# Channel sums of five layer norms split in two bf16 parts, on eight cores

## The chip, the cores and the metric

The kernel runs on the 8 cores of one Trainium2 chip. Each core computes one of the 8 sequences of the batch, and all cores run the same program on their own data; the weights are the same for all. The metric is the device time of the slowest core in microseconds. A core has a matrix engine (TensorE, in the profile PE), a vector engine (VectorE, DVE), an activation engine (ScalarE, ACT), a general engine (GpSimd, POOL) and a queue that only starts transfers (SyncE, SP).

## What is computed

```python
x = hidden_states                                  # (8, 2048, 2048) f32
h = layernorm(x)
proj, gate = h @ in_proj_w.T, sigmoid(h @ gate_proj_w.T)        # 4096 channels
X  = silu(causal_conv4(proj) + conv_b)
dt = softplus(einsum(X, dt_w) + dt_b)              # per head of 64 channels
s_t = exp(-dt * exp(A_log)) * s_{t-1} + dt * Bp * X             # scan over 2048 tokens
y  = (Cp * s + Dp * X) * gate
x  = x + layernorm(y @ out_proj_w.T)
g, u = silu(layernorm(x) @ fp8(gate_w) * gate_scale), layernorm(x) @ fp8(up_w) * up_scale
x  = x + layernorm((g * u) @ fp8(down_w) * down_scale)          # 6144 inner
layernorm(x) = (x - mean) / sqrt(var + 1e-5), over the 2048 channels
```

## The kernel before

Channels lie on the 128 partitions and tokens along the free dimension. The 2048 tokens are worked in two halves of 1024 (`TH`), each half in two parts of 512 columns (`TS`). The 2048 channels of x are 16 chunks (`NDC`) of 128, the inner 4096 are 32 chunks, the 6144 of the second block are 48.

The order of the work is written out by hand, engine by engine, and the engines wait for each other by counting semaphores. For TensorE it is: stage B of half 0 (input and gate products, convolution and scan on the other engines), stage C of half 0 (output product), B and C of half 1, stage D of half 0 (gate and up products), E of half 0 (down product), D of half 1, E of half 1. A product of one 128-channel chunk by 1024 tokens goes through `gemm` (L471): 32 matmuls of 128x512 for 16 input chunks.

A layer norm over channels is a sum over chunks and over partitions. VectorE adds the 16 chunks (`sums`, L1028 to L1035) into `acc_s` (values) and `acc_q` (squares, from ScalarE's L804), both f32 of 128x1024. Then TensorE adds over the partitions, by a matmul with a 128x128 matrix of 1/2048: the "totals". ScalarE and VectorE turn the totals in PSUM into the reciprocal deviation `r` and the product of mean and `r` (`mean_rstd`, L1011 and L1013). Each such norm of half the tokens is called an event:

- LN_X1: norm of x, half 1, taken during stage C of half 0, behind product d = 6. Wide: totals of both 512-column parts at once (`totals_wide`, L589 and L592).
- LN_A0: norm of the output product of half 0, wide, in the first pair of stage B of half 1.
- LN_X2_0: norm of the sum of x and that, half 0. VectorE makes that sum (`residual`, L1175 to L1182) during stage C of half 1 from x loaded again (`xr`, 256 KB each, from the SP queue). Its totals stand behind product d = 9.
- LN_A1 and LN_X2_1: the same two for half 1, in stage D of half 0. Split: the totals of columns 0 to 511 and 512 to 1023 stand at i = 10 and 12, and at i = 30 and 32 (`totals_split`, L606 and L608).
- LN_F0: norm of the down product of half 0, split, at i = 1 and 3 of stage D of half 1.
- LN_F1A and LN_F1B: the same for half 1, in 768 and 256 columns, in stage E.

In stage D VectorE evicts one of the products of each i (`fuse_mul`, L1204); in stage C ScalarE evicts each product (L897). All TensorE work goes through one queue in order, as does the work of each other engine. POOL starts the weight loads; those of stage C (`wC`) are 1 MB each.

The buffer `sqb` holds the squares of a chunk. `r_b` and `mr_b` hold `r` and its product with the mean, as bf16 of 128x1024.

Of the kernel before, what the change touches and what calls it, by code (L numbers as in the profile page):

```python
# [9 lines left out]
BF16 = mybir.dt.bfloat16  # L10
# [11 lines left out]
TH = 1024  # L22
TS = 512
NH = 2
EPS = 1e-5
NEV = 15
# [5 lines left out]
PART = (0, 1, 2, 3, 5, 7, 9, 10)  # L32
LN_X1, LN_A0, LN_X2_0, LN_A1, LN_X2_1, LN_F0, LN_F1A, LN_F1B = range(8)
# [9 lines left out]

FIN_V = (9, 11, 13, 15)
FIN_S = (0, 1, 2, 3, 4, 5, 6, 7, 8, 10, 12, 14)


ITEM_B = (0, 48)
# [12 lines left out]
def build_nc():  # L61
# [18 lines left out]
    with st:  # L80
        def sem(nm):
            return S_(nc.semaphore(nm))
# [30 lines left out]
        s_sq = sem("s_sq")  # L113
        v_as = sem("v_as")
        v_aq = sem("v_aq")
        t_tot = sem("t_tot")
        s_m = sem("s_m")
        v_m = sem("v_m")
# [38 lines left out]
        LNB = CONST + 3712  # L157
        W = LNB + 8192
        T = W + 24576
# [5 lines left out]
        def at(nm, off, n, dt):  # L165
            return nc.alloc_sbuf_tensor_at(nm, [128, n], dt, offset=off)
# [12 lines left out]
        ones_bf = at("ones_bf", CONST + 2784, 128, BF16)  # L179
        ones_f = at("ones_f", CONST + 3040, 128, F32)  # L180
# [41 lines left out]
        acc_s = at("acc_s", T, TH, F32)  # L222
        acc_q = at("acc_q", T + 4096, TH, F32)
        sqb = at("sqb", T + 8192, TH, F32)
        xf = at("xf", RC, 4 * TH, F32)
        rA = at("rA", RC + 16384, TH, BF16)
        mrA = at("mrA", RC + 18432, TH, BF16)
# [12 lines left out]
        P = [S_(nc.psum_tensor(f"P{j}", [128, TH], F32)) for j in range(4)]  # L240
# [4 lines left out]
        def tok(buf, j):  # L245
            return buf[:, j * TH:(j + 1) * TH]

        def sub512(buf, j):
            return buf[:, j * TS:(j + 1) * TS]

        def fin_bank(d):
            c = (d // 3 % 2) * TS
            return P[(2, 0, 1)[d % 3]][:, c:c + PASS[1][1]]
# [8 lines left out]
        def of_pass(buf, p, d=0):  # L262

            c = d * TH + PASS[p][0]
            return buf[:, c:c + PASS[p][1]]
# [102 lines left out]
        def sync_program(y):  # L368
# [84 lines left out]
            for d in range(NDC):  # L453
                if d in FIN_V:
                    y.wait_ge(v_fin, 3 * 2 * NDC + FIN_V.index(d) + 1)
                else:
                    y.wait_ge(s_fin, FIN_S.index(d) + 1)
                y.dma_start(out_h[d * 128:(d + 1) * 128, TH + 768:2 * TH],
# [8 lines left out]
        def tensor_program(t):  # L467
# [118 lines left out]
            def totals(part, pm, pq, subs, p0):  # L586

                for j, sub in enumerate(subs):
                    t.matmul(pm[:, (p0 + j) * TS:(p0 + j + 1) * TS], ones_f[:, :],  # L589
                             sub512(acc_s, sub), start=True, stop=True)  # L590
                for j, sub in enumerate(subs):
                    q = t.matmul(pq[:, (p0 + j) * TS:(p0 + j + 1) * TS], ones_f[:, :],  # L592
                                 sub512(acc_q, sub), start=True, stop=True)
                q.then_inc(t_tot, 1)

            def totals_wide(ev):
                t.wait_ge(v_as, NEV * (ev + 1))
                t.wait_ge(v_aq, NEV * (ev + 1))
                totals(PART[ev], P[2], P[3], (0, 1), 0)

            def totals_split(ev, sub):
                t.wait_ge(v_as, NEV * (ev + 1))
                t.wait_ge(v_aq, NEV * (ev + 1))
                if sub == 1:
                    t.wait_ge(v_m, 2 * (PART[ev] + 1))
                t.matmul(P[3][:, 0:TS], ones_f[:, :], sub512(acc_s, sub),  # L606
                         start=True, stop=True)
                t.matmul(P[3][:, TS:TH], ones_f[:, :], sub512(acc_q, sub),  # L608
                         start=True, stop=True).then_inc(t_tot, 1)

            def stage_c(h):
                n = ITEM_C[h]
# [35 lines left out]
            def stage_d(h):  # L648
                for i in range(NIC):
# [17 lines left out]
                    if h == 0 and i == 10:  # L667
                        t.wait_ge(v_m, 2 * (PART[LN_X2_0] + 1))
                        totals_split(LN_A1, 0)
# [28 lines left out]
            def x2_mm(d):  # L698
                if d >= 6:
                    if d - 6 in FIN_V:  # L700
                        t.wait_ge(v_fin, 3 * 2 * NDC + FIN_V.index(d - 6) + 1)
                    else:
                        t.wait_ge(s_fin, FIN_S.index(d - 6) + 1)
                t.matmul(fin_bank(d), ident[:, :], of_pass(x2all, 1, d), start=True, stop=False)
# [74 lines left out]
        def scalar_program(s):  # L779
# [182 lines left out]
            def stage_e1():  # L962
                for j in range(2 * NDC):
# [18 lines left out]
                    if j == NDC:  # L982
# [5 lines left out]
                        of_pass(r_b, 1), s_m, v_m)  # L988
                for d in FIN_S:
                    s.wait_ge(t_fin, d + 1)  # L990
# [16 lines left out]
        def vector_program(v):  # L1007
# [8 lines left out]
            def mean_rstd_wide(ev, r, mr):  # L1016
                mean_rstd(PART[ev], P[2][:, :], P[3][:, :], sqb[:, :], acc_q[:, :],
                          r[:, :], mr[:, :], s_m, v_m)
# [5 lines left out]
            def sums(ev, src0, src, d):  # L1024

                n = NEV * ev + d
                if d == 1:
                    v.tensor_add(acc_s[:, :], src0, src).then_inc(v_as, 1)  # L1028
                else:
                    v.wait_ge(v_as, n - 1)  # L1030
                    v.tensor_add(acc_s[:, :], acc_s[:, :], src).then_inc(v_as, 1)  # L1031
                v.wait_ge(s_sq, (NEV + 1) * ev + d + 1)
                if d >= 2:
                    v.wait_ge(v_aq, n - 1)
                v.tensor_add(acc_q[:, :], acc_q[:, :], sqb[:, :]).then_inc(v_aq, 1)  # L1035

            def setup():
                v.memset(ones_bf[:, :], 1.0 / D).then_inc(v_set, 1)
                v.memset(ones_f[:, :], 1.0 / D).then_inc(v_set, 1)
                v.memset(eps[:, :], EPS).then_inc(v_set, 1)  # L1040
                v.wait_ge(s_set, 1)
                v.tensor_scalar_mul(negA[:, :], etmp[:, :], -1.0).then_inc(v_set, 1)
                v.tensor_scalar_mul(BC[:, :], chanv[:, 64:96], 0.5).then_inc(v_set, 1)
                v.wait_ge(v_set, 5)
                v.tensor_mul(BC[:, :], BC[:, :], chanv[:, 32:64]).then_inc(v_set, 1)
                v.tensor_scalar_mul(Dp2[:, :], chanv[:, 96:128], 0.5).then_inc(v_set, 1)
                v.wait_ge(v_set, 7)
# [106 lines left out]
            def stage_c0():  # L1154
                edges()
                for q in range(NDC):
                    v.wait_ge(xf_in[q % 4], 16 * (q // 4 + 1))
                    if q >= 1:
                        sums(LN_X1, tok(xf, 0), tok(xf, q % 4), q)
                mean_rstd_wide(LN_X1, rA, mrA)  # L1160
                for d in range(NDC):
                    j = NDC + d
                    v.wait_ge(xf_in[j % 4], 16 * (j // 4 + 1))
                    v.tensor_mul(tok(tmpA, d % 2), tok(xf, j % 4), rA[:, :]).then_inc(v_ln1, 1)
                    v.wait_ge(v_ln1, 2 * d + 1)
                    v.tensor_sub(tok(ln1, d), tok(tmpA, d % 2), mrA[:, :]).then_inc(v_ln1, 1)
                for q in range(1, NDC):
                    v.wait_ge(s_ev, q + 1)
                    sums(LN_A0, tok(attn_0, 0), tok(attn_0, q), q)
# [22 lines left out]
            def stage_c1():  # L1192
                for d in range(NDC):
                    residual(0, d)
                    if d >= 1:
                        sums(LN_X2_0, tok(attn_0, 0), tok(attn_0, d), d)
                mean_rstd_wide(LN_X2_0, r_b, mr_b)
                for d in range(NDC):
                    norm2(0, d)
# [15 lines left out]
            def stage_d0():  # L1215
                for i in range(NIC):
                    if i == NCC:
                        v.wait_ge(x2_out[0], 16 * NDC)
                    fuse_mul(0, i)
                    if i == 2:  # L1220
                        v.wait_ge(s_ev, 2 * NDC)
                    if 2 <= i <= 9:
                        for q in (2 * (i - 2), 2 * (i - 2) + 1):
                            if q >= 1:
                                sums(LN_A1, tok(attn_1, 0), tok(attn_1, q), q)
                    if i in (11, 13):
                        mean_rstd_split(LN_A1, (i - 11) // 2)
                    if 14 <= i <= 29:
                        d = i - 14
                        residual(1, d)  # L1230
                        if d >= 1:
                            sums(LN_X2_1, tok(attn_1, 0), tok(attn_1, d), d)
                    if i in (31, 33):
                        mean_rstd_split(LN_X2_1, (i - 31) // 2)
                    if i == 34:
                        v.wait_ge(x2_out[1], 16 * NDC)
                    if 34 <= i <= 41:
                        norm2(1, 2 * (i - 34))
                        norm2(1, 2 * (i - 34) + 1)
# [14 lines left out]
            def stage_e0():  # L1254
                for d in range(1, NDC):
                    v.wait_ge(s_ff, d + 1)
                    sums(LN_F0, tok(ff_0, 0), tok(ff_0, d), d)

            def final_1(d):
                final(NDC + d, of_pass(ff_1, 0, d), of_pass(r_b, 0), of_pass(mr_b, 0),  # L1260
# [146 lines left out]
```

## Time and profile before

| | |
|---|---|
| median of 3 runs | 3479.22 us (3477.59 to 3480.35) |
| the profiled execution | 3477.96 us |
| its span, on the slowest core (1) | 3476.4 us |
| spans of the 8 cores | 3464.5 to 3476.4 us |
| mean granted TensorE clock | 0.994 to 0.996 of full |
| TensorE, VectorE, ScalarE, GpSimd busy | 98%, 38%, 25%, 6% |

The span is the time from the first to the last instruction on a core. The granted clock is the share of TensorE's full clock that it was given. A group row of the profile names the line of the kernel, the engine, the operation and the tiles written and read, and then the busy time in us and the mean of one in ns. A wait row names who waited, whose instruction released it, the us in total, the times and the longest. All times inside the execution are us from the start of the span.

### The profile page before, as it was taken

Reading aid. Unit: us, or ns where it says so; the run is one execution under the profiler, and the core shown is the slowest. Engines: PE = TensorE matmul, PEld = TensorE weight load, DVE = VectorE, ACT = ScalarE, POOL = GpSimd, SP = SyncE. Lnnn points to the kernel's source line nnn. Section 1 sums busy time; section 2 is a strip of 40 time slices with the busy share of each in tenths; the row PEclk is TensorE's granted clock in tenths of the full one; section 3 lists DMA queues with packets and bytes.
Section 4 is the critical chain, followed back from the end, with each engine's and each line's share of the span. In section 5 each row is a group of like instructions: output and inputs, shape, how many; then the busy total and the mean of one; then the engine's idle time right before and its main releaser. Section 6 shows DMA issues by size and latency. Waiting matters only on the chain.

```text
span 3476.4 us, 40228 instructions; the slowest of 8 cores (3464.5 to 3476.4 us)
## 1 busy us (share of the span) xinstructions
PE 3406.3 (98%) x16428; PEld 1613.0 (46%) x16428; DVE 1333.3 (38%) x1390; ACT 866.3 (25%) x851; POOL 198.8 (6%) x311
## 2 busy tenths in 40 slices
PE   6999999999999997999999999999999999999999
PEld 2444444444444443444444444444444444446667
DVE  6777675537777755132343220111122200100115
ACT  3555552235555411022111100000110000001112
POOL 0111100001111000000000000000000000000000
PEclk9999999999999998999999999999999999999999
DMA  6444447634333475433565336544356743331116
GB/s 148 73 75 76 76 77 183 157 73 73 73 73 73 79 153 118 57 37 37 83 96 77 37 37 83 78 79 71 35 76 99 125 42 37 37 52 46 55 59 203
DMA packets 72006, 279.66 MB, mean 80 GB/s; under 512 B 8208, under 2 KB 10384, under 8 KB 59536
## 3 DMA queue, kind: packets, MB, share of 16 engines
q0 software_dynamic: 34704, 188.78, 38.6%
q1 hardware_dynamic: 37120, 88.32, 7.8%
q8 instruction: 132, 2.16, 0.2%
q14 instruction: 50, 0.41, 0.0%
HBM read 528.74 MB, written 37.75 MB: 163 GB/s over the span
## 4 chain that ended last, share of the span: by engine, by line
PE 94%; DVE 3%; DMA 2%; issue 1%; ACT 0%; SPq 0%; DVEq 0%; ACTq 0%
PE P L471 82%; PE P L740 9%; DMA xr<-x 2%; PE P L533 1%; DVE tmph L1052 1%; DVE ln L1055 0%; DMA xh<-x 0%; DVE attn L1182 0%; PE P L489 0%; DVE cbuf L1086 0%; DVE acc_q L1035 0%; PE P L589 0%; DVE acc_s L1031 0%; PE P L608 0%; PE P L606 0%
## 5 line engine op out<-in xcount | busy, mean ns | idle before, releaser
L471 PE MATMUL P<-ln,wB 128*128 128x512 bf16 x3968 | 866.9, 379 | 0.4 <-DVE mr_b L1013 0.4
L471 PE MATMUL P<-ln,wD 128*128 128x512 bf16 x3072 | 663.9, 379 | 0.0
L471 PE MATMUL P<-attn,wD 128*128 128x512 bf16 x3072 | 663.5, 379 | 0.0
L471 PEld LDWEIGHTS P<-ln,wB 128*128 128x128 bf16 x3968 | 388.2, 98 | 469.1 <-issue 1.5
L1204 DVE SCALAR_TENSOR_TENSOR fuse<-P,usc_s,gtmp 128x1024 bf16<-128x1024 f32 x96 | 123.2, 1284 | 1061.3 <-PE P L471 1061.3
L471 PEld LDWEIGHTS P<-ln,wD 128*128 128x128 fp8e4 x3072 | 300.6, 98 | 363.8 <-issue 2.3
L471 PEld LDWEIGHTS P<-attn,wD 128*128 128x128 fp8e4 x3072 | 300.6, 98 | 363.1 <-issue 1.1
L471 PE MATMUL P<-comb,wC 128*128 128x512 bf16 x2048 | 446.8, 381 | 7.6 <-ACT attn L897 7.6
L1086 DVE SCALAR_TENSOR_TENSOR cbuf<-P,chanv_s,cbuf 128x1023 f32<-128x1023 f32 (+2 forms) x192 | 246.1, 1282 | 235.5 <-ACT cbuf L849 221.7
L740 PE MATMUL P<-fuse,wE 128*128 128x256 bf16 (+1 forms) x2304 | 333.8, 308 | 0.0
L471 PE MATMUL P<-fuse,wE 128*128 128x512 bf16 x1536 | 331.7, 379 | 0.0
L929 ACT ACTIVATE gtmp<-P,gsc_s 128x1024 bf16<-128x1024 f32 x96 | 107.0, 1114 | 895.7 <-PE P L471 895.7
L471 PEld LDWEIGHTS P<-comb,wC 128*128 128x128 bf16 x2048 | 200.8, 98 | 253.3 <-issue 14.7
L740 PEld LDWEIGHTS P<-fuse,wE 128*128 128x128 fp8e4 x2304 | 225.4, 98 | 108.3
L471 PEld LDWEIGHTS P<-fuse,wE 128*128 128x128 fp8e4 x1536 | 150.3, 98 | 181.2
L804 ACT ACTIVATE sqb<-attn 128x1024 f32<-128x1024 bf16 x60 | 63.3, 1055 | 314.8 <-DVE attn L1182 241.6
L1035 DVE TENSOR_TENSOR acc_q<-acc_q,sqb 128x1024 f32<-128x1024 f32 x90 | 110.3, 1225 | 50.3 <-ACT sqb L804 50.3
L849 ACT ACTIVATE cbuf<-P,chanv_s 128x1024 f32<-128x1024 f32 x64 | 77.0, 1204 | 205.9 <-PE P L471 185.6
L325 POOL DMA_DIRECT2D wD<-wgu x96 | 50.7, 528 | 1306.4 <-PE P L471 1290.4
L1031 DVE TENSOR_TENSOR acc_s<-acc_s,ff 128x1024 f32<-128x1024 f32 x14 | 17.2, 1225 | 255.9 <-ACT ff L957 255.9
L857 ACT ACTIVATE Xb<-cbuf 128x1024 bf16<-128x1024 f32 x64 | 67.4, 1053 | 146.0 <-DVE cbuf L1094 73.8
L57 ACT ACT_TABLE_LOAD x79 | 101.4, 1283 | 2.5 <-PEq L62 1.1
(124 smaller groups left out, 1656.4 us busy)
## 6 DMA issues: line engine op xcount, KB each, us to landing
wB<-wig POOLq DMA_DIRECT2D x64, 1024.0 KB, 9.0
wD<-wgu POOLq DMA_DIRECT2D x96, 512.0 KB, 8.4
wE<-wd POOLq DMA_DIRECT2D x48, 768.0 KB, 5.6
wC<-wo POOLq DMA_DIRECT2D x32, 1024.0 KB, 10.9
xf<-x SPq DMA_DIRECT2D x32, 512.0 KB, 10.2
xr<-x SPq DMA_DIRECT2D x64, 256.0 KB, 6.4
wd<-wE SPq DMA_DIRECT2D x16, 768.0 KB, 3.5
x2scr<-attn SPq DMA_DIRECT2D x32, 256.0 KB, 6.8
```

The source lines that it names most:

```text
L57: return eng.add_instruction(mybir.InstLoadActFuncSet(name=nc.get_next_instruction_name(), act_func_set_id=idx, ins=[], outs=[]))
L325: g.dma_start(wD[n % 3][:, :], wgu_h[i]).then_inc(w_in[n % 3], 16)
L471: mm = t.matmul(ps[:, sub * TS:(sub + 1) * TS], w[:, w0 + k * 128:w0 + (k + 1) * 128], mov[:, k * TH + sub * TS:k * TH + (sub + 1) * TS], ...
L533: mm = t.matmul(P[3][:, sub * TS:(sub + 1) * TS], dtx[:, (cc % 16) * 128:(cc % 16 + 1) * 128], Xb[:, (cc % 4) * TH + sub * TS:(cc % 4) * T ...
L740: mm = t.matmul(bank[:, c:e], wE[n % 3][:, k * 128:(k + 1) * 128], fuse[:, k * TH + c0 + c:k * TH + c0 + e], start=(k == 0), stop=(k == NI ...
L804: s.activation(sqb[:, :], src, AF.Square).then_inc(s_sq, 1)
L849: s.activation(tok(cbuf, cc % 2), P[cc % 2][:, :], AF.Identity, bias=cv(5, cc), scale=cv(9, cc)).then_inc(s_tap, 1)
L857: s.activation(tok(Xb, cc % 4), tok(cbuf, cc % 2), AF.Silu).then_inc(s_X, 1)
L929: s.activation(tok(gtmp, i % 2), P[2 * i % 3][:, :], AF.Silu, scale=gsc[:, i:i + 1]).then_inc(s_si, 1)
L1035: v.tensor_add(acc_q[:, :], acc_q[:, :], sqb[:, :]).then_inc(v_aq, 1)
L1086: v.scalar_tensor_tensor(cbuf[:, c0 + sh:c0 + TH], pj[:, 0:TH - sh], cv(6 + k, cc), cbuf[:, c0 + sh:c0 + TH], ALU.mult, ALU.add).then_inc( ...
L1204: v.scalar_tensor_tensor(tok(fuse, i), P[(2 * i + 1) % 3][:, :], usc[:, i:i + 1], tok(gtmp, i % 2), ALU.mult, ALU.mult).then_inc(v_fu, 1)
```

## The change

For the five events in `TWO_PART` VectorE now splits `acc_s` and `acc_q` into a bf16 part and the bf16 rest (`two_parts`: two casts, two subtractions), and TensorE adds both parts over the partitions with bf16 matmuls, each pair accumulated in PSUM (`totals_two`), where it had one f32 matmul. LN_A0, LN_F1A and LN_F1B stay as they are. The parts of the values lie in `s_two`, at the place of `sqb`; those of the squares in `q_hi` and `q_lo`, at the places of `r_b` and `mr_b`.

```diff
+TWO_PART = (LN_X1, LN_X2_0, LN_A1, LN_X2_1, LN_F0)
...
+        s_two = at("s_two", T + 8192, 2 * TH, BF16)
+        q_hi = at("q_hi", LNB, TH, BF16)
+        q_lo = at("q_lo", LNB + 2048, TH, BF16)
...
+            def totals_two(ev, sub, pm, pq):
+
+                t.wait_ge(v_two, 4 * (TWO_PART.index(ev) + 1))
+                c = sub * TS
+                t.matmul(pm, ones_bf[:, :], s_two[:, 2 * c:2 * c + TS], start=True, stop=False)
+                t.matmul(pm, ones_bf[:, :], s_two[:, 2 * c + TS:2 * c + 2 * TS],
+                         start=False, stop=True)
+                t.matmul(pq, ones_bf[:, :], q_hi[:, c:c + TS], start=True, stop=False)
+                return t.matmul(pq, ones_bf[:, :], q_lo[:, c:c + TS], start=False, stop=True)
+
             def totals_wide(ev):
                 t.wait_ge(v_as, NEV * (ev + 1))
                 t.wait_ge(v_aq, NEV * (ev + 1))
-                totals(PART[ev], P[2], P[3], (0, 1), 0)
+                if ev in TWO_PART:
+                    totals_two(ev, 0, P[2][:, 0:TS], P[3][:, 0:TS])
+                    totals_two(ev, 1, P[2][:, TS:TH], P[3][:, TS:TH]).then_inc(t_tot, 1)
+                else:
+                    totals(PART[ev], P[2], P[3], (0, 1), 0)
...
             def totals_split(ev, sub):
...
-                t.matmul(P[3][:, 0:TS], ones_f[:, :], sub512(acc_s, sub),
-                         start=True, stop=True)
-                t.matmul(P[3][:, TS:TH], ones_f[:, :], sub512(acc_q, sub),
-                         start=True, stop=True).then_inc(t_tot, 1)
+                totals_two(ev, sub, P[3][:, 0:TS], P[3][:, TS:TH]).then_inc(t_tot, 1)
...
+            def two_parts(ev):
+
+                n = 4 * TWO_PART.index(ev)
+                hi = bass.AP(s_two, 0, [[2 * TH, 128], [TH, 2], [1, TS]])
+                lo = bass.AP(s_two, TS, [[2 * TH, 128], [TH, 2], [1, TS]])
+                acc = bass.AP(acc_s, 0, [[TH, 128], [TS, 2], [1, TS]])
+                v.wait_ge(v_as, NEV * (ev + 1))
+                v.wait_ge(v_aq, NEV * (ev + 1))
+                v.tensor_copy(hi, acc).then_inc(v_two, 1)
+                v.tensor_copy(q_hi[:, :], acc_q[:, :]).then_inc(v_two, 1)
+                v.wait_ge(v_two, n + 1)
+                v.tensor_sub(lo, acc, hi).then_inc(v_two, 1)
+                v.wait_ge(v_two, n + 2)
+                v.tensor_sub(q_lo[:, :], acc_q[:, :], q_hi[:, :]).then_inc(v_two, 1)
```

`two_parts` is called by VectorE right behind the last `sums` of its event: before `mean_rstd_wide` for LN_X1 and LN_X2_0, in stage D of half 0 at i = 9 for LN_A1 and i = 29 for LN_X2_1, and at the end of stage E of half 0 for LN_F0.

## Rows read from the trace of the kernel before

**Rows 1.** The page: busy us, share of the span and instructions of each engine.

```profile
PE 3406.3 (98%) x16428; PEld 1613.0 (46%) x16428; DVE 1333.3 (38%) x1390; ACT 866.3 (25%) x851; POOL 198.8 (6%) x311
```

**Rows 2.** Waits of TensorE, core 1: us in total, times, longest.

```profile
PE P L589 <- DVE acc_q L1035: 19.2, 1, 19.2
```

**Rows 3.** The same wait on core 3 and on core 6.

```profile
PE P L589 <- DVE acc_q L1035: 14.5, 1, 14.5
...
PE P L589 <- DVE acc_q L1035: 21.3, 1, 21.3
```

**Rows 4.** Timeline around the totals of LN_X2_0: start us, us, what.

```profile
1365.79 1.23 DVE L1035 TENSOR_TENSOR acc_q<-acc_q,sqb 128x1024 f32<-128x1024 f32 x1
...
1367.16 3.75 PE L589 MATMUL P<-acc_s,ones_f 128*128 128x512 f32 x4 [19.22 <-DVE acc_q L1035]
...
1372.61 27.57 PE L471 MATMUL P<-comb,wC 128*128 128x512 bf16 x127
...
1379.05 0.69 DVE L1188 TENSOR_TENSOR ln<-attn,r_b 128x1024 bf16<-128x1024 bf16 x1
1379.84 0.69 DVE L1190 TENSOR_TENSOR ln<-ln,mr_b 128x1024 bf16<-128x1024 bf16 x1
1380.45 0.68 DVE L1188 TENSOR_TENSOR ln<-attn,r_b 128x1024 bf16<-128x1024 bf16 x1
```

**Rows 5.** Stretches by time: length, busy us of each engine, PEclk, DMA share, GB/s.

```profile
760.00:1260.00 500.00, 499.60 (x2315) 226.35 (x2314) 339.00 (x303) 250.71 (x227) 58.15 (x65) 1.00 0.43 81
...
1480.00:2170.00 690.00, 690.00 (x3183) 312.72 (x3181) 200.23 (x213) 106.46 (x102) 25.86 (x49) 1.00 0.49 61
```

**Rows 6.** Waits of VectorE for xr, 1210 to 1375 us, core 1.

```profile
DVE attn L1182 <- DMA xr<-x: 39.9, 15, 6.9
```

**Rows 7.** Timeline around the totals of LN_X1.

```profile
603.03 1.23 DVE L1035 TENSOR_TENSOR acc_q<-acc_q,sqb 128x1024 f32<-128x1024 f32 x1 [0.19 <-ACT sqb L804]
...
611.22 1.88 PE L589 MATMUL P<-acc_s,ones_f 128*128 128x512 f32 x4
...
614.65 10.52 PE L471 MATMUL P<-comb,wC 128*128 128x512 bf16 x48
```

**Rows 8.** Timeline around the first totals of LN_A1.

```profile
1598.84 1.23 DVE L1035 TENSOR_TENSOR acc_q<-acc_q,sqb 128x1024 f32<-128x1024 f32 x1 [0.18 <-ACT sqb L804]
...
1607.44 1.02 PE L606 MATMUL P<-acc_s,ones_f 128*128 128x512 f32 x2
...
1608.14 0.53 POOL L325 DMA_DIRECT2D wD<-wgu  x1 [13.29 <-PE P L471]
...
1609.15 5.13 PE L471 MATMUL P<-ln,wD 128*128 128x512 bf16 x23
```

**Rows 9.** The stretch of LN_X2_0's totals, columns as in rows 5.

```profile
1367.00:1373.00 6.00, 5.84 (x10) 2.52 (x11) 0.01 (x1) 0.13 (x1) 0.00 (x0) 0.66 0.15 50
```

**Rows 10.** VectorE by line and shape: busy us, mean ns, idle before.

```profile
L1128 DVE TENSOR_TENSOR_SCAN drv<-dkb,carry,drv 128x1024 f32<-128x1024 f32 x32 | 75.3, 2353 | 3.3
...
L1164 DVE TENSOR_TENSOR tmpA<-xf,rA 128x1024 bf16<-128x1024 f32 x16 | 19.6, 1222 | 15.0 <-DMA xf<-x 14.8 <-DVE mrA L1013 0.2
...
L1190 DVE TENSOR_TENSOR ln<-ln,mr_b 128x1024 bf16<-128x1024 bf16 x16 | 11.1, 693 | 1.7
...
L1071 DVE CAST xbf<-xh 128x512 bf16<-128x512 f32 x16 | 6.7, 430 | 3.2 <-PE P L484 3.2
```

**Rows 11.** Timeline around the first totals of LN_X2_1.

```profile
1879.19 1.23 DVE L1035 TENSOR_TENSOR acc_q<-acc_q,sqb 128x1024 f32<-128x1024 f32 x1
...
1887.14 1.02 PE L606 MATMUL P<-acc_s,ones_f 128*128 128x512 f32 x2
```

**Rows 12.** Timeline around the first totals of LN_F0.

```profile
2459.66 1.23 DVE L1035 TENSOR_TENSOR acc_q<-acc_q,sqb 128x1024 f32<-128x1024 f32 x1
2471.07 1.28 DVE L1204 SCALAR_TENSOR_TENSOR fuse<-P,usc_s,gtmp 128x1024 bf16<-128x1024 f32 x1 [10.18 <-PE P L471]
2484.54 1.02 PE L606 MATMUL P<-acc_s,ones_f 128*128 128x512 f32 x2
```

More of the change, by code:

```diff
@@ L115, in build_nc @@
         v_aq = sem("v_aq")
+        v_two = sem("v_two")
         t_tot = sem("t_tot")
@@ L1159, in stage_c0 @@
                         sums(LN_X1, tok(xf, 0), tok(xf, q % 4), q)
+                two_parts(LN_X1)
                 mean_rstd_wide(LN_X1, rA, mrA)
@@ L1196, in stage_c1 @@
                         sums(LN_X2_0, tok(attn_0, 0), tok(attn_0, d), d)
+                two_parts(LN_X2_0)
                 mean_rstd_wide(LN_X2_0, r_b, mr_b)
@@ L1225, in stage_d0 @@
                                 sums(LN_A1, tok(attn_1, 0), tok(attn_1, q), q)
+                        if i == 9:
+                            two_parts(LN_A1)
                     if i in (11, 13):
@@ L1232, in stage_d0 @@
                             sums(LN_X2_1, tok(attn_1, 0), tok(attn_1, d), d)
+                        if i == 29:
+                            two_parts(LN_X2_1)
                     if i in (31, 33):
@@ L1257, in stage_e0 @@
                     sums(LN_F0, tok(ff_0, 0), tok(ff_0, d), d)
+                two_parts(LN_F0)
             def final_1(d):
```

## The prediction, made before the changed kernel was run

> **What bounds the kernel now.** I began with the page's busy table [rows 1]: TensorE is busy 98% of the span, VectorE 38%. So the question for each edit is only whether it shortens TensorE's own work, or lengthens one of the few waits in it. The waits of TensorE [rows 2] show that one of them is large: 19.2 us before L589, released by VectorE's acc_q (L1035). I then asked the same of the other cores: each has this single wait, between 14.5 us (core 3) and 21.3 us (core 6) [rows 3]. The timeline [rows 4] puts it in stage C of half 1, after d = 9: it is the total of LN_X2_0. The stretches by stage [rows 5] show the rest: TensorE has work for 499.60 of 500 us in stage B of half 1, and for all of 690 us in stage D of half 0. Whatever TensorE saves there, the end comes earlier by as much.
>
> Why the 19.2 us? The waits of VectorE in that stretch tell: 39.9 us of them are for loads of xr, in 15 waits [rows 6]. VectorE's residual and sums of 16 chunks end at 1367.02 us [rows 4]. The program has the totals behind the tenth product, in order, and TensorE is there 19 us too soon. So here an operation put on VectorE between the last sum and the total is added to the end at full length.
>
> **What is removed and added on TensorE.** Five events lose four f32 totals of 512 columns each: 20 in all. Two events are wide (LN_X1, LN_X2_0), three split in two halves (LN_A1, LN_X2_1, LN_F0). Each f32 matmul shows as two records. At the full clock the wide event of LN_X1 runs from 611.22 us to the next product at 614.65: 3.43 us for four [rows 7]. A half of LN_A1 runs from 1607.44 to 1609.15: 1.71 us for two, the same 0.857 us for each [rows 8]. In place come 40 bf16 matmuls of 128x512. The products around give their pace: 127 end-to-end records in 27.57 us [rows 4], which is 0.216 us with the last one's tail left out (a record lasts 0.379 us, as they overlap). Four totals become eight such: 1.73 us. Each event so saves 3.43 - 1.73 = 1.70 us, and five save 8.5 us.
>
> At LN_X2_0 the records start 0.85 us apart at first, since TensorE comes out of its wait with the lower granted clock (0.66 of full over 1367 to 1373 us, that is partly at 1.2 GHz) [rows 9]. From 1367.16 to 1372.61 the four totals take 5.45 us against 3.43, so the low clock costs 2.0 us. I take it that this is paid in the new kernel too, partly by the products behind the shorter totals, and that the saving in work stays 1.70 us. Should a longer gap cost more, the nearest row bounds it by one more such loss, 2.0 us: the sum below would be -2.8 in place of -4.8. The Trainium skill (TensorE: Matmul & The Clock Gate, section on HAM oscillation) says that a long enough idle gap makes TensorE start cold, at half its clock, once for each gap. By that rule the gap, cold already, buys no second loss when it grows, and the sum is -4.8; the trace agrees as far as a 19.2 us gap shows this one loss.
>
> **What is added on VectorE.** For each event two casts f32 to bf16 of 128x1024 and two subtractions of f32 and bf16 with bf16 out. No cast of this size is in the trace. The cast of 128x512 takes 0.43 us, so twice the columns at most 0.86, and the fast bf16 subtraction takes 0.69 for 1024 columns [rows 10]: I take 0.69 for the cast. The subtraction with an f32 operand is as L1164, 1.22 us [rows 10]. Back to back an instruction's start follows the last one's by 0.08 us less than the record lasts: L1190 lasts 0.69, and the next starts after 0.61 [rows 4]; for 1.22 I take 1.14. The sub waits in the routine are for the copy before last or the one before, with another instruction between, so they are met. From the last sum's end: 0.09 for its semaphore (my estimate, from the 0.10 between dependent steps such as 1379.05 + 0.69 and 1379.84), 0.61 + 0.61 + 1.14, and 1.23 for the last with its end: 3.68 us. Bounds: all four at the fast pace gives 0.09 + 3 x 0.61 + 0.69 = 2.6 us; all four at the slow one, 0.09 + 3 x 1.14 + 1.23 = 4.7 us. The extra wait of TensorE for v_two replaces the one for v_aq as the last to be met, and I add nothing for it (0.14 us from the last sum's end to L589's start, before as after).
>
> The Trainium skill (Advanced Engine Details and Errata, Mode Summary) says that VectorE's two-port modes share a port with GpSimd and that the two block each other. A fast f32 cast would be such a mode. GpSimd's DMA issue lasts 0.53 us [rows 8], so by the rule a collision would make the 3.68 us some 4.2 and the gain 0.5 us less. The trace has none in this place: GpSimd's next issue waits for TensorE.
>
> **Where it lies on the path, where not.** LN_X2_0: on the path at its full 3.68 us, on every core. Net there: +3.68 - 1.70 = +2.0 us. Queued behind are mean_rstd and norm2 of half 0 on VectorE, 16 chunks of about 1.4 us; TensorE still has six products of stage C, each of 64 matmuls at 0.216 us (13.8 us), so these aren't late.
>
> LN_X1: the last sum ends at 604.26, TensorE comes at 611.22 [rows 7]: 6.96 us of cover, 3.3 left over. LN_A1: 1600.07 against 1607.44, 7.4 us [rows 8]. LN_X2_1: 1880.42 against 1887.14, 6.7 us [rows 11]. LN_F0: the sum ends at 2460.89 against 2484.54, 23.7 us, and VectorE's next eviction starts at 2471.07 after 10.18 us idle [rows 12]. In the split events VectorE's next task on TensorE's path is the eviction by L1204 of the product just ahead of the totals, so it has about the same cover. If that cover were gone, the cost would be the excess alone. No DMA is moved. The transfers that wait for v_x2 are issued after the residual's own increments, ahead of the split. The parts lie in sqb, r_b and mr_b, whose readers are done by then, so I see no new wait for a buffer.
>
> Does LN_X1's saving survive the 19.2 us wait? That wait ends by a chain that starts when VectorE leaves stage B, and stage B is paced by TensorE (499.60 of 500). So it moves along.
>
> **Sum.** 5 x 1.70 = 8.5 us less, 3.68 more: -4.8 us, with the bounds -5.9 and -3.8. The profiled execution took 3477.96 us (span 3476.4 and 1.6 around it), so 3473.1; it is 1.26 us below the median of 3479.22. Against the median: **3474.4 us**, 0.14% less. A change of 0.2%, 7 us, is about what a measurement of this kernel can tell from none; so the forecast is "no change", on the fast side.
>
> **Rivals.**
> - *The wait takes nothing more (faster).* The wait at LN_X2_0 hangs on when xr lands: between cores the wait differs by 6.8 us [rows 3], with the same instructions on each. If the loads fall better by as much as the split takes, the whole 8.5 us shows: 3479.2 - 8.5 = 3470.7. For it: that spread. Against: nothing in the change moves these loads against each other, and three runs lie within 2.8 us. To pass 7 us it needs 2.2 us of luck on the slowest core.
> - *The split is slow and its cover is gone (slower).* Should the casts or subtractions run at the pace of the scan (2.35 us, L1128 [rows 10]), four make 9.5 us. At LN_X2_0 that is 9.5, at LN_X1 9.5 - 7.0 = 2.5, at LN_A1 2.1, at LN_X2_1 2.8: 16.9 - 8.5 = +8.4 us, 3487.6. With s for the split the sum is 4s - 7.0 - 7.4 - 6.7 - 8.5: it is zero at s = 7.4 us and passes +7 at 9.2. Against: the rows of casts and of subtractions show 1.23 or less.
> - *The xr chain gets worse (slower).* Stage C of half 1 now begins 1.7 us earlier. Should one more load of xr fall behind a load of wC then, it costs up to 6.9 us, the longest wait for xr [rows 6]: -4.8 + 6.9 = +2.1 us, 3481.3. Against: both kinds of load move with TensorE and VectorE alike, and the last of them is issued before the split starts. It stays within 0.2%.
> - *The totals save nothing.* If TensorE's pace here were set by something else than passes, such as the gap in weight loads, eight matmuls would take the 3.43 us: +3.7 us, 3482.9. Against: the products load weights for each matmul at 0.216 us.
>
> **Chances.** Forecast 0.68; nothing more at the wait, or luck of its size, 0.17; slow split 0.03; worse xr chain 0.08; no saving 0.04. The forecast's own range with the spread of runs (1.5 us each way) is 3471 to 3477.5. Faster by over 0.2% (below 3472.3) takes the lucky rival and a sliver of the forecast: 0.19. Slower by over 0.2% (above 3486.2): the slow split and a bad combination of the others, 0.05. Within: 0.76. The range for 8 in 10: from 3469, a little below the full 8.5 us, to 3481, the worse chain.
>
> **What would show it.** In the changed profile: the 12-record groups of f32 on L589, L592 shrink to the four calls of LN_A0, those of L606, L608 are gone, and 40 bf16 matmuls from s_two, q_hi and q_lo stand at 0.216 us apart; TensorE's wait at LN_X2_0 is 18 to 25 us, by 3 to 4.5 longer on each core, now released by q_lo; no TensorE wait at the other four; casts of 0.69 and subtractions of 1.22 us. Wrong it would be if the wait at LN_X2_0 grew by other than 2.6 to 4.7 us on most cores, if the totals there took more than at full clock plus 2 to 3 us, or if a new wait for VectorE stood in stage D.

## The result and the profile after

The changed kernel takes 3472.35 us (median of 21 runs) against 3477.31 us of the kernel before (21 runs). The ratio is 0.9985, with a 95% interval from 0.9978 to 0.9992: 5.2 us or 0.15% less, between 2.8 and 7.7 us. The forecast was -4.8 us and 0.14%. Timed once more later, the ratio was 0.9987 (0.9978 to 0.9996). The profiled execution took 3474.29 us, with a span of 3472.8 us on core 4. In some executions the cores of one half of the chip, or of both, show a lower granted clock and the time is over 1% longer; the ratios, their intervals and the mean spans below leave these out.

**The totals.** The timeline around the totals of LN_X1, core 4 (start us, us, what), answers to [rows 7]:

```profile
602.47 1.22 DVE L1054 TENSOR_TENSOR acc_q<-acc_q,sqb 128x1024 f32<-128x1024 f32 x1 [0.19 <-ACT sqb L823]
603.80 0.69 DVE L1064 CAST s_two<-acc_s 128x1024 bf16<-128x1024 f32 x1
604.41 0.69 DVE L1065 CAST q_hi<-acc_q 128x1024 bf16<-128x1024 f32 x1
605.01 1.22 DVE L1067 TENSOR_TENSOR s_two<-acc_s,s_two 128x1024 bf16<-128x1024 f32 x1
606.14 1.22 DVE L1069 TENSOR_TENSOR q_lo<-acc_q,q_hi 128x1024 bf16<-128x1024 f32 x1
...
610.09 0.38 PE L608 MATMUL P<-s_two,ones_bf 128*128 128x512 bf16 x1
...
610.30 0.38 PE L609 MATMUL P<-s_two,ones_bf 128*128 128x512 bf16 x1
...
611.60 0.38 PE L612 MATMUL P<-q_lo,ones_bf 128*128 128x512 bf16 x1
...
611.81 6.42 PE L479 MATMUL P<-comb,wC 128*128 128x512 bf16 x29
```

The eight bf16 matmuls take from 610.09 to 611.81, 1.72 us, where four f32 ones took 3.43 [rows 7]. The split lasts from the end of the last sum (603.69) to 607.36: 3.67 us, and TensorE comes 2.7 us later. It is the same at LN_A1, where the cover is read twice. TensorE comes at 1609.05, 3.7 us behind the split, and the idle time of VectorE before its next eviction is 4.05 us:

```profile
1604.12 1.22 DVE L1069 TENSOR_TENSOR q_lo<-acc_q,q_hi 128x1024 bf16<-128x1024 f32 x1
...
1609.05 0.38 PE L608 MATMUL P<-s_two,ones_bf 128*128 128x512 bf16 x1
...
1609.39 1.28 DVE L1240 SCALAR_TENSOR_TENSOR fuse<-P,usc_s,gtmp 128x1024 bf16<-128x1024 f32 x1 [4.05 <-PE P L479]
...
1609.91 2.32 PE L479 MATMUL P<-ln,wD 128*128 128x512 bf16 x10
```

In the kernel before that idle time was 8.09 us, on its core 1:

```profile
1608.15 1.28 DVE L1204 SCALAR_TENSOR_TENSOR fuse<-P,usc_s,gtmp 128x1024 bf16<-128x1024 f32 x1 [8.09 <-PE P L471]
```

**The one open place.** The timeline of LN_X2_0, core 4, answers to [rows 4]:

```profile
1365.00 1.22 DVE L1054 TENSOR_TENSOR acc_q<-acc_q,sqb 128x1024 f32<-128x1024 f32 x1
1366.33 0.69 DVE L1064 CAST s_two<-acc_s 128x1024 bf16<-128x1024 f32 x1
...
1368.67 1.22 DVE L1069 TENSOR_TENSOR q_lo<-acc_q,q_hi 128x1024 bf16<-128x1024 f32 x1
...
1370.04 0.58 PE L608 MATMUL P<-s_two,ones_bf 128*128 128x512 bf16 x1 [26.24 <-DVE q_lo L1069]
...
1370.42 0.63 PE L609 MATMUL P<-s_two,ones_bf 128*128 128x512 bf16 x1
1370.84 0.63 PE L611 MATMUL P<-q_hi,ones_bf 128*128 128x512 bf16 x1
1371.27 0.63 PE L612 MATMUL P<-q_lo,ones_bf 128*128 128x512 bf16 x1
...
1373.40 4.87 PE L479 MATMUL P<-comb,wC 128*128 128x512 bf16 x18
```

Before, TensorE started 0.14 us behind the end of the last sum. Now it starts 3.82 us behind it (1366.22 to 1370.04), and its wait names q_lo. So the 3.7 us stand open, as forecast. Then the totals start 0.38 us apart once and 0.42 or 0.43 us apart from there on, at the low clock: the eight take 3.36 us (1370.04 to 1373.40) against 1.72 at LN_X1. The stretches around it (length, busy us of PE, PEld, DVE, ACT, POOL, then PEclk, DMA share, GB/s):

```profile
1363.00:1370.00 7.00, 0.00 (x0) 0.00 (x0) 6.61 (x8) 1.97 (x2) 0.00 (x0) 0.50 0.37 112
1370.00:1376.00 6.00, 5.96 (x17) 2.19 (x18) 1.17 (x1) 1.02 (x1) 0.00 (x0) 0.58 0.00 0
```

The clock stands at 0.50, that is 1.2 GHz, in the wait, and comes back between 1370 and 1376.

But the wait itself is longer than the sum says. By core, before it was 14.9, 19.2, 15.0, 14.5, 16.4, 16.6, 21.3 and 17.1 us, mean 16.9. After, the waits of TensorE on cores 0, 1 and 7 read

```profile
PE P L608 <- DVE q_lo L1069: 24.3, 1, 24.3
...
PE P L608 <- DVE q_lo L1069: 21.4, 1, 21.4
...
PE P L608 <- DVE q_lo L1069: 20.1, 1, 20.1
```

and the mean of all eight is 22.9: 6.0 more, by 2.2 to 10.2 us. The experiments had to tell whether the change does that, or the loads of xr do it from one execution to the next.

### The profile page after: what moved, and what is told of

Its sections match the earlier page's. It is cut to its first block, busy times and chain, and to the rows that moved or that the text cites. A ratio compares the mean times of both kernels' runs of the same rounds, so it can differ in the third digit from the quotient of the medians.

```text
span 3472.8 us, 40278 instructions; the slowest of 8 cores (3465.1 to 3472.8 us)
## 1 busy us (share of the span) xinstructions
PE 3398.3 (98%) x16428; PEld 1608.2 (46%) x16428; DVE 1350.7 (39%) x1410; ACT 865.9 (25%) x851; POOL 198.3 (6%) x311
## 4 chain that ended last, share of the span: by engine, by line
PE 94%; DVE 3%; DMA 2%; issue 1%; ACT 0%; DVEq 0%; SPq 0%; ACTq 0%
PE P L479 82%; PE P L759 9%; DMA xr<-x 2%; PE P L541 1%; DVE tmph L1086 1%; DVE ln L1089 0%; DVE attn L1217 0%; DMA xh<-x 0%; DVE acc_q L1054 0%; PE P L497 0%; DVE cbuf L1120 0%; DVE acc_s L1050 0%; PE P L489 0%; PE P L492 0%; DVE attn L1212 0%
## 5 line engine op out<-in xcount | busy, mean ns | idle before, releaser
L1050 DVE TENSOR_TENSOR acc_s<-acc_s,ff 128x1024 f32<-128x1024 f32 x14 | 17.1, 1225 | 255.6 <-ACT ff L976 255.6
## 6 DMA issues: line engine op xcount, KB each, us to landing
wB<-wig POOLq DMA_DIRECT2D x64, 1024.0 KB, 10.2
```

## Experiments

All eight kernels were timed beside the kernel before, the first four on one chip and the other four on another. Since the slowest of eight cores is also a matter of luck, the table gives, beside the ratio of times, the mean span of the eight cores over the timed executions, less that of the kernel before on the same chip (3471.4 us for the first four, 3472.4 for the others). By the scatter of the executions the standard error of such a difference is 0.4 to 0.7 us. The names are explained with each experiment.

| kernel | ratio (95%) | mean span of 8 cores, us to before |
|---|---|---|
| x20_only | 1.0014 (0.9996 to 1.0033) | +2.2 (+3.6 with one execution of 3514 us) |
| all_but_x20 | 0.9983 (0.9972 to 0.9993) | -5.9 |
| before_later | 0.9933 (0.9920 to 0.9947) | -24.2 |
| after_later | 0.9906 (0.9893 to 0.9920) | -32.3 |
| after_again | 0.9987 (0.9978 to 0.9996) | -4.9 |
| dbl_x20 | 0.9995 (0.9986 to 1.0005) | -1.1 |
| dbl_four | 0.9987 (0.9977 to 0.9998) | -4.4 |
| later_dbl_x20 | 0.9908 (0.9894 to 0.9922) | -32.3 |

**The open event alone, and all but it.**

```diff
-TWO_PART = (LN_X1, LN_X2_0, LN_A1, LN_X2_1, LN_F0)
+TWO_PART = (LN_X2_0,)                       # x20_only
+TWO_PART = (LN_X1, LN_A1, LN_X2_1, LN_F0)   # all_but_x20
```

The events left out keep their f32 totals and have no split.

> The kernel before with the split and the bf16 totals at LN_X2_0 alone. Theory (the split of 3.7 us lies open behind the wait for the sums, the totals save 1.7): +2.0 us, ratio 1.0006. Rival (the split at LN_X2_0 costs nothing, hidden by when xr lands): -1.7 us, 0.9995. Rival (a longer gap also costs a second stretch at the low clock): +4 us, 1.0012. In the profile the totals of LN_X2_0 at the low clock start 0.43 us apart.

> The changed kernel with LN_X2_0 left as before: four events, 16 f32 totals replaced. Theory (each event with cover saves 1.70 us, nothing is added): -6.8 us against before, ratio 0.9980, and no wait of TensorE at these four; the wait at LN_X2_0 as before, 14 to 21 us. Rival (LN_X1's saving is lost in the wait at LN_X2_0): -5.1 us, 0.9985. Rival (the split at LN_X2_0 costs nothing): less gain than the changed kernel, -6.8 against -8.5.

x20_only is 2.2 us longer by the mean span, where +2.0 was expected. That leaves out one execution of 3514 us, which the ratio holds; the ratio alone, from 0.9996 to 1.0033, decides nothing. The mean wait at LN_X2_0 is 20.8 us against 16.9, 3.9 more, and the totals start 0.43 us apart. all_but_x20 gains 5.9 us of the 6.8. Its waits at LN_X2_0 are those of before, 15.5 to 21.2 us, mean 17.9. TensorE waits at none of the four events. Together: the four events with cover give the gain, and the fifth takes part of it back.

Whether LN_X1's 1.7 us come through stage B and C is read at VectorE's first residual of half 0. Its mean start over the cores is 1217.1, 1216.9 and 1216.9 us in the three profiles with LN_X1 as before (the kernel before, x20_only, before_later). In the three with it changed and one split (the changed kernel, all_but_x20, after_later) it is 1215.3, 1215.5 and 1215.6: 1.5 us earlier. In after_again, dbl_x20 and later_dbl_x20, on the second chip, it is 1216.3 to 1216.5, 0.5 us earlier; the kernel before was not profiled there. So some or all of the 1.7 us comes through, and the spread of 1 us hides how much. And from ScalarE's last eviction of stage C to the end (means of eight cores) it is 2021.1, 2021.2 and 2021.0 us in the first three. In the changed kernel, after_again and all_but_x20 it is 2015.6, 2015.6 and 2016.4: 4.7 to 5.5 us less, where three split events at 1.70 us make 5.1.

**The split made twice.**

```diff
+                if ev in DOUBLE:      # dbl_x20: (LN_X2_0,); dbl_four: the other four
+                    m = 4 * DOUBLE.index(ev)
+                    v.tensor_copy(hi, acc).then_inc(v_pre, 1)
+                    v.tensor_copy(q_hi[:, :], acc_q[:, :]).then_inc(v_pre, 1)
+                    v.wait_ge(v_pre, m + 1)
+                    v.tensor_sub(lo, acc, hi).then_inc(v_pre, 1)
+                    v.wait_ge(v_pre, m + 2)
+                    v.tensor_sub(q_lo[:, :], acc_q[:, :], q_hi[:, :]).then_inc(v_pre, 1)
+                    v.wait_ge(v_pre, m + 4)
                 v.tensor_copy(hi, acc).then_inc(v_two, 1)
```

> The changed kernel with the split made twice on VectorE at LN_X2_0 (four more instructions of the same forms, the second result is used). Theory (whatever VectorE does there is open): +3.7 us over the changed kernel, so about -1.3 us against before, ratio 0.9996. Rival (the loads of xr set the end and the split is partly hidden): no more than 1 us over the changed kernel. In the profile the wait of TensorE ends 3.7 us later behind the last sum.

> The changed kernel with the split made twice at the other four events: 7.3 us each in place of 3.7. Theory (there it is covered by 6.7 to 7.4 us, and at LN_F0 by more): at most 0.6 us at LN_X1 and LN_X2_1, so within 1.2 us of the changed kernel, ratio against before 0.9985 to 0.9989. Rival (any added VectorE work counts): +14.8 us over the changed kernel, ratio 1.0028.

> The changed kernel once more, beside these three on the same chip: -5 us against before, ratio 0.9985; each theory takes it as the base.

dbl_x20 is 3.8 us above after_again by the mean span, for 3.7 us of instructions: one for one. From the last sum to the first total it is now 7.5 us on all cores, where it was 3.8. The timeline of LN_X2_0, core 6, has both splits one behind the other, with TensorE behind the second:

```profile
1363.56 1.23 DVE L1058 TENSOR_TENSOR acc_q<-acc_q,sqb 128x1024 f32<-128x1024 f32 x1
1364.88 0.69 DVE L1070 CAST s_two<-acc_s 128x1024 bf16<-128x1024 f32 x1
...
1367.23 1.22 DVE L1075 TENSOR_TENSOR q_lo<-acc_q,q_hi 128x1024 bf16<-128x1024 f32 x1
1368.55 0.69 DVE L1077 CAST s_two<-acc_s 128x1024 bf16<-128x1024 f32 x1
...
1370.90 1.22 DVE L1082 TENSOR_TENSOR q_lo<-acc_q,q_hi 128x1024 bf16<-128x1024 f32 x1
...
1372.27 0.59 PE L612 MATMUL P<-s_two,ones_bf 128*128 128x512 bf16 x1 [28.89 <-DVE q_lo L1082]
```

dbl_four adds four times as much work for VectorE, 14.7 us, and is 0.6 us above after_again, which is no more than the error of such a difference. The cover of 6.7 to 7.4 us that I had read all but holds 7.3. The waits of TensorE on its core 0 show what sticks out: there are now two for q_lo, the second of 0.6 us. It stands at LN_X2_1, where 6.7 us of cover were read, and is the same on all eight cores.

```profile
PE P L612 <- DVE q_lo L1082: 21.9, 2, 21.3
...
1881.47 0.38 PE L612 MATMUL P<-s_two,ones_bf 128*128 128x512 bf16 x1 [0.59 <-DVE q_lo L1082]
```

**Where the 6 us of wait come from.** From the profiles I took, for each core, the time from VectorE's first residual of half 0 to the start of the totals of LN_X2_0, and took the splits off (3.67 us each). The means are 142.4 us before, 143.4 in all_but_x20, 142.7 in dbl_four, 144.0 in x20_only, 143.4 in dbl_x20, 144.4 in after_again and 147.0 in the profile of the changed kernel. That one is the exception, and the same kernel profiled again is not. So the 6.0 us are 3.7 of the split and 4.7 of this longer chain, less 1.8 since the chain started earlier and 0.5 since TensorE came later. The waits of VectorE for xr in 1210 to 1375 us grew by as much as the chain: in the mean of the cores they are 33.2 us before, 38.0 in the profile of the changed kernel and 35.4 in after_again. On core 4 and then on core 0 of the changed kernel they were

```profile
DVE attn L1217 <- DMA xr<-x: 42.3, 14, 7.6
...
DVE attn L1217 <- DMA xr<-x: 37.3, 10, 6.2
```

where the same two cores had, before,

```profile
DVE attn L1182 <- DMA xr<-x: 30.7, 11, 6.3
...
DVE attn L1182 <- DMA xr<-x: 28.5, 9, 5.5
```

The instructions are the same, and the loads landed later in this execution, which was also the longest of the 16 that the ratio uses. Why they landed later no run shows.

**The total three products later.** If TensorE waits only because the total stands too early in its order, it can stand elsewhere.

```diff
-AFTER_EVICT_1 = ((0, 2), (2, 5), (5, 7), (7, 10), (10, 12), (12, 15), (15, 16))
+AFTER_EVICT_1 = ((0, 3), (3, 5), (5, 7), (7, 10), (10, 11), (11, 13), (13, 14), (14, 16))
...
-                    if h == 1 and d == 9:
+                    if h == 1 and d == 12:
                         t.wait_ge(s_gth, 2 * NCC)
...
-                    if 2 <= d <= 8:
+                    if 2 <= d <= 9:
...
-                    if d == 9:
+                    if d == 12:
                         inv_std_wide(LN_X2_0, r_b)
```

> The kernel before, f32 totals, with the total of LN_X2_0 moved from behind product 9 to behind product 12 of stage C, and ScalarE's squares spread so that no eviction stands behind a square whose residual is late. Theory (TensorE waits there only because the in-order total comes too soon): the wait of 14 to 21 us and the 2 us at the low clock behind it go, and most of the 2 to 7 us of waits for evictions: -18 to -28 us, ratio 0.992 to 0.995. Rival (the wait only moves on, to the evictions or to the start of stage D, since norm2 is late): within 0.2%.

> The changed kernel with the same move of LN_X2_0's total. Theory (the split is now covered too, so all five events save 1.70 us each): 8.5 us less than before_later, -27 to -37 us against before, ratio 0.9894 to 0.9922. Rival (the split costs its 3.7 us wherever it stands): 4.8 us less than before_later. TensorE has no wait at LN_X2_0.

> after_later with the split made twice at LN_X2_0. Theory (once the total stands three products later the split has about 10 us of cover): as after_later within 1 us, ratio against before 0.9906. Rival (norm2 or the evictions behind it are now what is late): +3.7 us.

before_later gains 24.2 us with the f32 totals left as they were. The edit moves the total and also spreads ScalarE's squares anew; the two were not run apart. The wait for the sums, 16.9 us in the mean, is gone on all cores, and with it the 2.4 us that the low clock cost behind it. The waits for evictions, 0.8 to 5.7 us, are what is left of this stage; their mean is 2.7 us where it was 5.0. That makes 21.6 us, and the other 2.6 are not accounted for. Core 1 of after_later has 4.8 us of waits for evictions:

```profile
PE P L479 <- ACT attn L916: 4.8, 3, 4.0
```

after_later is 8.1 us below before_later, where five events at 1.70 us make 8.5. The split is covered here. The timeline of after_later, core 1, shows 22 us between it and the totals, where I had expected about 10, and the totals at the full clock, 0.22 us apart:

```profile
1360.45 1.22 DVE L1069 TENSOR_TENSOR q_lo<-acc_q,q_hi 128x1024 bf16<-128x1024 f32 x1
...
1383.63 0.38 PE L608 MATMUL P<-s_two,ones_bf 128*128 128x512 bf16 x1
1383.85 0.38 PE L609 MATMUL P<-s_two,ones_bf 128*128 128x512 bf16 x1
...
1385.36 4.91 PE L479 MATMUL P<-comb,wC 128*128 128x512 bf16 x22
```

With a second split at that place, later_dbl_x20 has the same mean span, -32.3: the same four instructions cost 3.8 us in one order and, to within about 1 us, nothing in the other. after_later beats both kernels of this study: median 3444.19 us, 0.94% below the one before.

## Why the prediction was right, and where it missed

- **Work saved on TensorE, 1.70 us an event, 8.5 in all.** Right: 1.72 us for eight matmuls, so 1.71 saved. The full amount shows only where nothing is open: 8.1 us between before_later and after_later.
- **The split, 3.68 us, with bounds of 2.6 and 4.7.** It measured 3.67. The casts took 0.69 us and the subtractions 1.22, as the nearest rows had it.
- **Open at LN_X2_0, covered at four events.** Right, and shown by doubling: 3.8 us for 3.7 at the one, 0.6 us for 14.7 at the four. The rival of a wait that takes nothing more falls with that.
- **Net at LN_X2_0, +2.0 us.** x20_only gave +2.2, and the changed kernel against all_but_x20 +1.0, from different chips. Both mean spans have the sign; the size is known to about 1 us.
- **The low clock is paid once.** Counted from the start of the totals to the next eviction, against the same work at full clock (17.5 us in before_later, 15.8 in after_later), the loss was 2.4 us in the mean before, 2.1 after and 1.8 in dbl_x20, with waits of 16.9, 22.9 and 24.7 us. A longer wait bought no more loss. By the rule of the Trainium skill (TensorE: Matmul & The Clock Gate, section on HAM oscillation) a long enough idle gap makes TensorE start cold, once for each gap, and these losses agree.
- **LN_X1's saving comes through.** In part at least: the chain starts 1.5 us earlier in the first three profiles and 0.5 us in those of the second chip, which has none of the kernel before.
- **The check on the wait missed.** I had written that the prediction would be wrong if the wait at LN_X2_0 grew by other than 2.6 to 4.7 us on most cores. In the profile it did so on five of eight (9.4, 2.2, 10.2, 5.5 and 9.8), and 18 to 25 us did not hold cores 2, 4 and 6, the highest with 26.2. The failure is in the check. It compared the whole wait. That ends a chain which holds 35 to 42 us of waits for xr and which differs by 2.6 us, in the mean of the cores, between the two profiles of the changed kernel; on core 0 the wait is 24.3 us in one and 17.9 in the other. The part that the change touches, from the last sum to the first total, was 3.82 us for 0.14.
- **The rivals.** The slow split and the unchanged totals are excluded by the timeline. A worse xr chain did happen in the profiled execution, by 4.7 us. The runs as a whole show no sign that the change brings it.

What stays open is the last microsecond: why all_but_x20 gained 5.9 and not 6.8 us, and why it and x20_only together give -3.7 us where the changed kernel has -4.9. The mean span differs by about 1 us from one execution to the next, so neither is far from the noise.

## What to carry to other kernels

Work that is moved from the bounding engine to an idle one is free only where the idle engine is not what is waited for, so read the time from its last instruction to the consumer's start at each place, and not its busy share. Here four places had at least 6.7 us of cover and took 3.7 us for nothing; the fifth gave back more than its own saving. A wait of that kind is also worth more than the change that uncovers it. Placing one total behind a later product, in the orders of TensorE and ScalarE, gave 24 us where the new arithmetic gave 5.

## What the runs showed of the hardware

An f32 total of 512 columns takes TensorE 0.857 us at full clock and a bf16 one 0.215, a ratio of four, so a value split in two bf16 parts is summed in half the time of f32. A subtraction of an f32 and a bf16 operand with bf16 out runs at the pace of f32 (1.22 us for 1024 columns), while the cast of f32 to bf16 runs at nearly twice that (0.69 us). A chain of 142 to 147 us that waits for loads of xr varied by 4.7 us in the mean of eight cores among these profiles, and by 2.6 between two of one kernel, which I had not expected.
